# A down projection in a block form of 7 products for 8, with its act operands stored in fp32 and streamed back

## The diff under test

The down product of a super is done in one stage for both chunks, in the block form that gate and up have: 20 of the 21 full F tiles form ten pairs, and each of seven phases runs over the ten pairs with four output tiles in four PSUM banks (two groups of four banks in turn). The last full tile, the remainder and the adapters are done in the ordinary way, in four of the phases. The seven act operands of a pair (A11, A12 and S4 are act tiles as they are; S1, S2, S3 and A22 are differences that VectorE forms in the gate stage) are stored in HBM in fp32, unsplit, and streamed back through a ring of six buffers, where ScalarE and VectorE split them. The weight sums S1 and S2 are formed by GpSimd, S3 and S4 by VectorE, in the space that the inputs of gate and up held. After the phases, ScalarE and VectorE copy and add the four-bank sums into the outputs of both chunks; then come the two expert stages. The stores of split act tiles and their loads are gone, the inputs of the next super are loaded and split in the expert stages rather than in the down stage, and several PSUM banks and buffers have other places.

```diff
-O_D = (O_GU + 7 * FT, O_GU + 7 * FT + 2 * (FT + 1) + 2 * (KT + 1))
-O_B = (O_D[0] + 2 * (FT + 1), O_D[1] + 2 * (FT + 1))
+O_D = O_GU + 7 * FT
...
+PAIRS = (FT - 1) // 2
+PHASE = (0, 10, 22, 32, 42, 54, 66)
+WITH_STD = {A12: (0, 0), S3: (1, 1), S4: (1, 0), A22: (0, 1)}
...
-DOWN_BANK = (2, 3, 0, 1, 6, 7, 4, 5)
...
-    act_d = nc.dram_tensor("act_d", (CHUNKS, FT + 1, P, 2, TOK), fp32).ap()
+    op_d = nc.dram_tensor("op_d", (SUPERS, PAIRS, 7, P, TOK), fp32).ap()
...
-        stage = sb("stage", [P, 4, 2, TOK], f32r)
+        stage = sb("stage", [P, 2, 2, TOK], f32r)
+        t_tmp = sb("t_tmp", [P, 4, TOK], fp32)
...
+        ps_da, ps_db = [bank[n] for n in A_BANK], [bank[n] for n in B_BANK]
...
+            def op_load(s, m):
+                ph, fp = divmod(m, PAIRS)
+                if fp == 0:
+                    sp.wait_ge(op_stored[ph], 16 * PAIRS * (s + 1))
+                if m >= RING:
+                    before = divmod(m - RING, PAIRS)
+                    sp.wait_ge(slab_used, s * OPS + down_op(before[0], before[1]) + 1)
+                sp.dma_start(x_tile[OP_LO[m % RING]], op_d[s, fp, ph]).then_inc(op_full[m % RING], 16)
...
+                for m in range(6, 7 * PAIRS):
+                    op_load(s, m)
+                    if m < 9:
+                        a12(s, 2 * m - 8)
+                        a12(s, 2 * m - 7)
+                    elif m < 19:
+                        a22(s, m - 9)
...
+            def store_even(s, fp):
+                pool.wait_ge(gated, 3 * (FT * s + 2 * fp) + 1)
+                pool.dma_start(op_d[s, fp, A11], X[0]).then_inc(op_stored[A11], 16)
+
+            def store_odd(s, fp):
+                n = FT * s + 2 * fp + 1
+                step = 4 * (PAIRS * s + fp)
+                pool.wait_ge(op_calc, step + 1)
+                pool.dma_start(op_d[s, fp, S1], t_tmp[:, 0]).then_inc(op_stored[S1], 16)
+                pool.wait_ge(gated, 3 * n + 1)
+                pool.dma_start(op_d[s, fp, A12], X[1]).then_inc(op_stored[A12], 16)
+                pool.wait_ge(gated, 3 * n + 3)
+                pool.dma_start(op_d[s, fp, S4], Y[1]).then_inc(op_stored[S4], 16)
+                for k, ph in ((2, S3), (3, S2), (4, A22)):
+                    pool.wait_ge(op_calc, step + k)
+                    pool.dma_start(op_d[s, fp, ph], t_tmp[:, k - 1]).then_inc(op_stored[ph], 16)
+
+            def down_s1(s, fp):
+                pool.wait_ge(a22_full[fp // 2], 32 * (s + 1))
+                pool.wait_ge(d_s3, PAIRS * s + fp + 1)
+                pool.tensor_tensor(x_tile[A21_AT[fp]], x_tile[A21_AT[fp]], x_tile[A22_AT[fp]], ALU.add).then_inc(d_s1, 1)
+
+            def down_s2(s, fp):
+                pool.wait_ge(d_s1, PAIRS * s + fp + 1)
+                pool.tensor_tensor(x_tile[A22_AT[fp]], x_tile[A22_AT[fp]], x_tile[S3_AT[fp]], ALU.subtract).then_inc(d_s2, 1)
...
-                for i in range(FT):
-                    store_act(s, i, 0)
-                    store_act(s, i, 1)
-                    if i == 0:
-                        store_rem(s, 0)
-                        store_rem(s, 1)
+                for fp in range(PAIRS):
+                    store_even(s, fp)
+                    store_odd(s, fp)
+                for fp in range(PAIRS):
+                    down_s1(s, fp)
+                    down_s2(s, fp)
...
 
             def act_high(s, i, t):
                 n = FT * s + i
-                tile = (2 * i + t) % 4
                 ae.wait_ge(gated, 3 * n + (3 if t else 1))
-                if i >= 2:
-                    ae.wait_ge(pdn_done, s * ENTRIES + i)
-                    ae.wait_ge(act_stored[tile], 16 * ((FT // 2 + (tile < 2)) * s + i // 2))
-                elif i == 0:
+                if i >= 1:
+                    ae.wait_ge(pdn_done, s * ENTRIES + i + 1 if i > 1 else s * ENTRIES + 2)
+                else:
                     ae.wait_ge(t_ready[T3], HK * (s + 1))
                 src = Y[i % 2] if t else X[i % 2]
-                rnd(stage[:, tile, 0], src).then_inc(act_hi, 1)
+                rnd(stage[:, t, 0], src).then_inc(act_hi, 1)
+
+            def op_high(s, m):
+                if m >= 7 * PAIRS:
...
+                    if p in (10, 11):
+                        if p == 10:
+                            ae.wait_ge(slab_used, d0 + PHASE[A12])
+                            ae.wait_ge(act_ready, 2 * FT * (s + 1))
+                            for ph in (A11, A12, S4):
+                                ae.wait_ge(op_stored[ph], 16 * PAIRS * (s + 1))
+                        for h in (0, 1) if p == 10 else (2, 3):
+                            rnd(V[h], ps_da[h][:]).then_inc(d_copied, 1)
...
+            def sums_even(s, fp):
+                n = FT * s + 2 * fp
+                ve.wait_ge(gated, 3 * n + 3)
+                ve.wait_ge(op_stored[S1], 16 * (PAIRS * s + fp))
+                if s + fp > 0:
+                    ve.wait_ge(op_calc, 4 * (PAIRS * s + fp))
+                ve.tensor_tensor(t_tmp[:, 0], Y[0], X[0], ALU.subtract).then_inc(op_calc, 1)
+
+            def sums_odd(s, fp):
+                n = FT * s + 2 * fp + 1
+                step = 4 * (PAIRS * s + fp)
+                ve.wait_ge(gated, 3 * n + 3)
+                ve.wait_ge(op_stored[S3], 16 * (PAIRS * s + fp))
+                ve.tensor_tensor(t_tmp[:, 1], Y[1], Y[0], ALU.subtract).then_inc(op_calc, 1)
+                ve.wait_ge(op_calc, step + 1)
+                ve.wait_ge(op_stored[S2], 16 * (PAIRS * s + fp))
+                ve.tensor_tensor(t_tmp[:, 2], Y[1], t_tmp[:, 0], ALU.subtract).then_inc(op_calc, 1)
+
+            def sums_last(s, fp):
+                step = 4 * (PAIRS * s + fp)
+                ve.wait_ge(op_calc, step + 3)
+                ve.wait_ge(op_stored[A22], 16 * (PAIRS * s + fp))
+                ve.tensor_tensor(t_tmp[:, 3], X[1], t_tmp[:, 2], ALU.subtract).then_inc(op_calc, 1)
+
+            def op_low(s, m):
+                if m >= 7 * PAIRS:
+                    return
+                ve.wait_ge(op_hi, 7 * PAIRS * s + m + 1)
+                low_part(x_op(OP_LO[m % RING]), x_tile[OP_LO[m % RING]], x_op(OP_HI[m % RING])).then_inc(op_ready, 1)
+
+            def down_s3(s, fp):
+                last = s * OPS + O_GU + 7 * (FT - 1)
+                u = s * UNITS + down_unit(A11, fp)
+                ve.wait_ge(raw_full[u % RAW], unit_full(u))
+                ve.wait_ge(a21_full[fp // 2], 32 * (s + 1))
+                ve.wait_ge(slab_used, last + (A12 if fp < 6 else S1) + 1)
+                ve.tensor_tensor(x_tile[S3_AT[fp]], raw[:, u % RAW, fp % 2 * HK * P:(fp % 2 + 1) * HK * P], x_tile[A21_AT[fp]],
+                                 ALU.subtract).then_inc(d_s3, 1)
+
+            def down_s4(s, fp):
+                ve.wait_ge(slab_ready, s * OPS + down_op(A12, fp) + 1)
+                ve.wait_ge(d_s2, PAIRS * s + fp + 1)
+                ve.tensor_tensor(x_tile[A12_AT[fp]], x_tile[A12_AT[fp]], x_tile[A22_AT[fp]], ALU.subtract).then_inc(d_s4, 1)
+
+            def dn_low(c, t, h, src):
+                ve.wait_ge(dn_hi, c * KT + h + 1)
+                low_part(dn(t, 1, h), src, dn(t, 0, h)).then_inc(dn_ready, 1)
...
+                d0 = at0 + O_D
+                for p in range(O_B[0] - O_D):
+                    if p == 0:
+                        op_low(s, 2)
+                        gate_tail(s, FT - 1)
+                    lo(d0 + p + LEAD)
+                    if p + 3 < O_B[0] - O_D and down_at(p + 3)[1] is not None:
+                        op_low(s, PAIRS * down_at(p + 3)[0] + down_at(p + 3)[1])
+                    if p == 0:
+                        act_low(s, FT - 1, 0)
+                        act_low(s, FT - 1, 1)
+                    if p + 3 < PAIRS:
+                        down_s3(s, p + 3)
+                    if p == 2:
+                        ve.wait_ge(p_hi, 3 * s + 3)
...
+                    if 22 <= p < 22 + PAIRS:
+                        down_s4(s, p - 22)
+                    if p in (22, 23):
+                        if p == 22:
+                            ve.wait_ge(slab_used, d0 + PHASE[S2])
+                            ve.wait_ge(d_copied, 12 * s + 4)
+                            ve.wait_ge(slab_used, at0 + O_D)
+                        for h in (0, 1) if p == 22 else (2, 3):
+                            ve.tensor_tensor(x_tile[C11_AT[h]], V[h], ps_db[h][:], ALU.add).then_inc(d_sum, 1)
...
+                def down(ph, fp, ps, start):
+                    n = at0 + down_op(ph, fp)
+                    m = PAIRS * ph + fp
+                    ready(n)
+                    pe.wait_ge(op_ready, 7 * PAIRS * s + m + 1)
+                    for h in range(HK):
+                        last = three(ps[h][:], op_tile(n, 0, h), op_tile(n, 1, h), x_op(OP_HI[m % RING]), x_op(OP_LO[m % RING]), start)
+                        if ph == A22 and fp == PAIRS - 1 and h < HK - 1:
+                            last.then_inc(down_done, 1)
+                    last.then_inc(slab_used, 1)
+
```

(232 more changed lines are left out.)

550 lines of the change are left out of this document (298 added, 252 removed).

## The program it belongs to

```python
def lora_add(base, inp, A, B):
    t = jnp.einsum('bri,bni->bnr', A[0][lora_indices], inp)
    return base + jnp.einsum('bor,bnr->bno', B[0][lora_indices], t) * 0.5
# F = 2752, H = 1024, rank 16
gate = lora_add(jnp.einsum('bnh,fh->bnf', x, W_gate), x, A_gate, B_gate)
up = lora_add(jnp.einsum('bnh,fh->bnf', x, W_up), x, A_up, B_up)
act = jax.nn.silu(gate) * up
down = lora_add(jnp.einsum('bnf,hf->bnh', act, W_down), act, A_down, B_down)
...
# experts, on down
weights, selected = jax.lax.top_k(jnp.einsum('bsd,ed->bse', down, gate_w), 2)
result = jnp.einsum('bsd,od->bso', down, base_w) + base_b
low = jnp.einsum('bsd,erd->ebsr', down, lora_A)
result = result + 2.0 * jnp.einsum('ebsr,eor,bse->bso', low, lora_B, w_full)
return x + result
```

## Where the time went without the edit

| what | before |
|---|---|
| time, median of 3 runs | 1685.22 us (1681.84 to 1685.67) |
| the profiled execution, its own time | 1682.29 us |
| span of that execution | 1680.5 us |
| TensorE matmul busy | 1649.0 us, 98%, 7,244 matmuls |
| TensorE weight load busy | 1342.9 us, 80% |
| VectorE busy | 863.3 us, 51% |
| ScalarE busy | 611.6 us, 36% |
| GpSimd busy | 113.2 us, 7% |
| granted TensorE clock | 0.998 |
| DMA | 256.86 MB, mean 153 GB/s |

### Profiler output for the unedited kernel

One profiled execution on the slowest core, in us unless ns is written; L12 is line 12 of the kernel. 1 busy time (PEld: TensorE's weight loads), 2 busy tenths in 40 slices (PEclk: granted clock), 3 DMA queues, 4 the chain that ended last, 5 costly groups with the idle time before them and its releaser, 6 DMA issues.

```text
span 1680.5 us, 19434 instructions
## 1 busy us (share of the span) xinstructions
PE 1649.0 (98%) x7244; PEld 1342.9 (80%) x7244; DVE 863.3 (51%) x1415; ACT 611.6 (36%) x1068; POOL 113.2 (7%) x189
## 2 busy tenths in 40 slices
PE   6899999999999999999998999999999999999999
PEld 4688888888878878887877888888888788788877
DVE  8766666666643343443457666666665422432242
ACT  6544444444432232333245444444444322322231
POOL 0000000000003301000100000000000000020001
PEclk9999999999999999999999999999999999999999
DMA  5333333333248936864434333333332655365532
GB/s 189 126 113 113 113 113 113 113 113 114 100 159 324 331 113 236 298 207 142 153 124 138 116 116 115 115 114 114 114 114 81 244 206 192 113 223 200 190 120 82
DMA packets 81664, 256.86 MB, mean 153 GB/s; under 512 B 10338, under 2 KB 12514, under 8 KB 81570
## 3 DMA queue, kind: packets, MB, share of 16 engines
q1 hardware_dynamic: 62834, 189.80, 34.3%
q0 software_dynamic: 18736, 65.81, 10.5%
HBM read 197.90 MB, written 57.67 MB: 152 GB/s over the span
## 4 chain that ended last, share of the span: by engine, by line
PE 94%; DVE 3%; DMA 1%; issue 1%; SPq 0%; ACT 0%; DVEq 0%; ACTq 0%
PE bank L1111 94%; DMA raw<-in_w_stream 1%; DVE xr L750 1%; DVE w L750 0%; DMA x_raw<-in_x_t 0%; DVE phl L750 0%; PE bank L1343 0%; DVE r_mv L839 0%; DVE adn L750 0%; SPq L322 0%; DVE ev L979 0%; ACT r_mv L500 0%; ACT ev L500 0%; DVE x_raw L812 0%; SPq L286 0%
## 5 line engine op out<-in xcount | busy, mean ns | idle before, releaser
L1111 PE MATMUL bank<-xr,w 128*128 128x512 f32 x4552 | 1077.2, 391 | 23.4 <-DVE xr L750 15.7
L1111 PEld LDWEIGHTS bank<-xr,w 128*128 128x128 f32 x4552 | 856.4, 188 | 211.4 <-issue 16.4
L750 DVE TENSOR_TENSOR w<-raw,w 128x512 fp32r<-128x512 f32 (+1 forms) x386 | 270.9, 707 | 487.5 <-ACT w L500 487.3
L1111 PE MATMUL bank<-stage,w 128*128 128x512 f32 x2080 | 477.3, 389 | 0.0
L1111 PEld LDWEIGHTS bank<-stage,w 128*128 128x128 f32 x2080 | 390.5, 188 | 81.2
L500 ACT ACTIVATE w<-raw 128x512 fp32r<-128x512 f32 (+1 forms) x386 | 238.6, 624 | 524.5 <-PE bank L1111 445.2
L750 DVE TENSOR_TENSOR w<-s_tmp,w 128x512 fp32r<-128x512 f32 x168 | 115.4, 688 | 192.6 <-ACT w L500 192.6
L500 ACT ACTIVATE ev<-bank 128x512 f32<-128x512 f32 x126 | 75.3, 597 | 251.0 <-PE bank L1111 250.9
L500 ACT ACTIVATE w<-s_tmp 128x512 fp32r<-128x512 f32 x168 | 104.9, 626 | 121.7 <-PE bank L1111 63.8
L443 POOL DMA_DIRECT2D act_d<-stage x84 | 44.9, 534 | 909.8 <-DVE stage L750 909.7
L1111 PE MATMUL bank<-r_mv,b_st 128*128 128x512 f32 x208 | 73.4, 390 | 1.3 <-DVE r_mv L839 1.3
(11 more groups left out here) (93 smaller groups left out, 651.4 us busy)
## 6 DMA issues: line engine op xcount, KB each, us to landing
raw<-in_w_stream SPq DMA_DIRECT2D x210, 512.0 KB, 4.6
act_d<-stage POOLq DMA_DIRECT2D x84, 512.0 KB, 5.2
stage<-act_d SPq DMA_DIRECT2D x82, 512.0 KB, 3.8
b_raw<-in_b_gu SPq DMA_DIRECT2D x88, 128.0 KB, 2.6
x_raw<-in_x_t SPq DMA_DIRECT2D x32, 256.0 KB, 5.1
ev<-in_x_t POOLq DMA_DIRECT2D x32, 256.0 KB, 3.7
out<-ev POOLq DMA_DIRECT2D x31, 256.0 KB, 2.7
x_tmp<-in_x_t SPq DMA_DIRECT2D x16, 256.0 KB, 3.8
```

What stands on the lines that cost most here:

```text
L750: return ve.tensor_tensor(dst, src, high.bitcast(fp32), ALU.subtract)
L1111: return pe.matmul(ps, left, right, start=start, stop=stop, skip_group_check=True)
```

## Measured

Run time went down by 2.9%.

The kernel after takes 1635.49 us (median; 1634.48 to 1635.99), where the kernel before takes 1685.45 us with the runs made beside it: a ratio of 0.9707, 95% interval 0.969 to 0.9724. It is 50 us faster. The profiled execution took 1634.48 us, with a span of 1632.7 us.

A forecast was written before the change was run, and what follows sets the result against it. TensorE, busy for 98% of the span, sets the time, so the number of matmuls is the price: 1685.2 - 54.2 (240 matmuls fewer) + 4 (new waits entering down) = 1635 us, range 1626 to 1658.

The forecast's parts named there:

- the matmul count: Down product: 1,872 matmuls after, for 2,080 plus 32 before; 240 fall away, 54.2 us, all on the path.
- the extra: Two entries into down: 2 to 3 us of new waits at each, first operands and sums late; 4 in the sum.
- The price of a matmul: Down stage: 0.226 us each, from 531 matmuls in a 120 us stretch where TensorE does not wait.
- the subtractions in the gate stage: Gate stage: about 40 on VectorE per pair of chunks, 0.69 us each, on 273 of 440 us busy, beside TensorE.
- the ring of six buffers: Down stage: 140 streamed operands, split in 0.63 us ScalarE and 0.69 us VectorE each, beside TensorE.
- the strongest way to a slower kernel: Down's operand ring fails to cover store, landing and split: 140 stalls of 0.5 us, about 1701 us; chance of slower 0.05.
- the 40 weight sums on GpSimd: Down stage: 40 sums of 1.3 us each, needed many slabs later, so beside TensorE.

## Review

### Why the prediction was right: the matmul count set the gain, and the extra was in part elsewhere than it said

**The main cause.** The kernel is 50 us faster because the block form needs 240 matmuls fewer in down, 1,872 for 2,112, and TensorE sets the time before and after, at 98% busy. When 240 matmuls were put back into the new kernel, with all else left as it was, it took 1690.22 us: 54.7 us more than the 1635.49 us of the changed kernel, so that nothing of the gain was left.

**The price of a matmul.** The prediction took 0.226 us each from a stretch of the down stage without waits, 54.2 us for 240. The run with the matmuls put back gives 54.7 / 240 = 0.228 us. This term was right.

**What lies beside TensorE.** The prediction held that the subtractions in the gate stage would not matter. They did not: VectorE went from 273 to 296 us busy in 440 us there, and TensorE's waits between 40 and 480 us are of the same three kinds as before, 6.1 us for 5.6 us. It also held that the ring of six buffers, through which the stored operands come back, would keep up, and named the other case, a stall at each of 140 operands, as the strongest way to a slower kernel. TensorE waited for a ring operand six times in all, 3.5 us together.

**The extra of 4 us.** The prediction put 2 to 3 us of new waits at each of the two entries into down, 4 us in its sum, and nothing inside. TensorE's waits did grow by 4.0 us, from 28.2 to 32.2 us, but not there alone: each entry took 1.3 us, 0.8 us for the first operand and 0.5 us for the last act tile; four waits inside the first down stage took 1.9 us; the others came out 0.5 us shorter. So the size of this term was met in part by luck. That the sum met the median to half a microsecond is luck, too: runs of the kernel before lie 4 us apart, and in the two profiled executions (1682.29 and 1634.48 us) TensorE's busy time fell by 52.0 us and not by 54.2.

**The step that failed.** The prediction said that the 40 weight sums on GpSimd are needed many slabs later, and so lie off the path. Their results were in time, but while they run, VectorE's splits take 1.69 us for 0.69 us. Two splits for each slab of weights (one of the slab, one of the operand) are then 3.4 us against TensorE's 2.7 us, and after some slabs the lead is used up: these are the four waits inside the first down stage. With these sums on VectorE, too, the kernel took 1631.58 us, 3 to 4 us less, and the waits inside down were gone, while VectorE's busy time fell by 19 us with 40 operations more. With twenty useless adds more on GpSimd in each down stage, it took 1652.28 us, 16.8 us more.

The waits are only 1.9 us of what the sums cost. In the window from 486 to 700 us TensorE got 938 matmuls done with the sums on VectorE and 923 in the kernel after, and 15 x 0.226 = 3.4 us. By the profile's spans the matmul ahead of a wait runs out for 0.39 us, where the next would have started after 0.23 us; by that estimate four waits cost some 0.7 us beyond their idle time, and the rest of the difference is not explained.

The trace of the kernel before already held this price, in the stretch of its down stage from which the matmul's price was taken. GpSimd's sums for the next inputs run there at 1.30 us each, and the splits of VectorE, 0.69 us each where GpSimd adds nothing, average 0.88 us; one beside such a sum took 2.17 us. These are the group of splits between 500 and 620 us, and one of them with the sum beside it:

```profile
L750 DVE TENSOR_TENSOR w<-raw,w 128x512 fp32r<-128x512 f32 x45 | 38.4, 880 | 72.5 <-ACT w L500 72.4
```

```profile
530.67 2.17 DVE L750 TENSOR_TENSOR w<-raw,w 128x512 fp32r<-128x512 f32 x1 [8.41 <-ACT w L500]
```

```profile
530.97 1.31 POOL L460 TENSOR_TENSOR x_tmp<-x_tmp 128x512 f32<-128x512 f32 x1
```

VectorE was busy for 46.78 of 120 us there, so it cost nothing; in the new down stage VectorE has the operands to split as well.

The Trainium skill, "SBUF — State Buffer", section "Who interferes with whom", says that a VectorE instruction with two SBUF inputs contends with a GpSimd instruction that reads SBUF, and that one with at most one SBUF input, outside VectorE's two-port modes, does not. The traces agree with both: 1.52 to 1.78 us for most splits and weight sums from SBUF while GpSimd adds, 0.64 us for sums with one input in PSUM at the same time.

**What the old form would have given.** With 240 matmuls left out of the old kernel it took 1636.32 us, 48 us less and not 54, since weight slabs and act tiles then came too late: 5.5 us of waits at 0.98 of the DMA time, and a lower granted clock. The new form reads and writes less (224.38 MB for 256.86 MB) and has no such wait. The smaller traffic earned nothing by itself, as TensorE did not wait for transfers in the old kernel's down stage. That it is what lets the new form keep the gain is likely but not shown: the 240 were left out of eight act tiles in a row of each chunk, and leaving out fewer from each of all 21 was not tried.

**What stays open.** Why the second down stage, with the same sums and the same slow splits, had no wait inside was not tried. Two things differ in the first. Two more of VectorE's operations there, one of them forming adapter weights, are slowed at the start of the sums, to 2.31 and 1.79 us, where their like in the second stage took 1.28 and 0.69 us; that is 2.1 us of lead. And GpSimd's sums for the next super's inputs follow at once; two of the four waits come after these have begun, and the two earlier ones are not explained by them.

### What to carry to other kernels

When one engine is busy nearly all the time, count the instructions that a change takes from it, price them at their pace in a stretch without waits, and then ask of each addition whether it stays off that engine. "Needed much later" is not enough for work on a helper engine: GpSimd's adds cost nothing by their own lateness, but they cost time by what they did to VectorE, which feeds TensorE. Such a price can stand in the trace before the change: look at what the other engines' operations take while the helper runs. Before work goes to GpSimd to relieve VectorE, compare what VectorE saves (0.69 us a sum here) with what its other operations lose meanwhile (1.0 us each).

### What the runs showed of the hardware that was not expected

- VectorE operations with both inputs in SBUF took 1.69 us instead of 0.69 us while GpSimd ran 128x512 fp32 adds, one of each per 1.70 us in turn; GpSimd's own adds went from 1.30 us to 1.62 to 1.74 us. Beside adds that have the same tile as both inputs, which averaged 1.38 us in one stretch, VectorE's took 1.52 us. In the kernel before, a split took 2.17 us beside a sum that stayed at 1.31 us. VectorE operations with one input in PSUM stayed at 0.64 us.
- With the twenty more adds on GpSimd, three waits of 1.3 to 2.5 us within 14 us came with a granted clock of 0.87 and 0.84 over two windows of 10 us, so the clock was at the lower of its two levels, 1.2 GHz, for part of them; with the waits of up to 0.8 us in the down stages of the kernel after it stayed at 1.00. The windows below 1.00 sum to 5.1 us short of full clock, which at most is its share in the 6.5 us by which TensorE's busy time grew.
